# Half of the input tiles loaded a second time with features on the partitions, in place of their transposes

**Trace summary.** How to read it: one execution, slowest core, us unless ns; L and a number is a source line. 1 busy time by engine, 2 the same in 40 slices (tenths; PEclk the granted TensorE clock), 3 DMA queues, 4 the chain that set the end, 5 groups by cost and what they waited for, 6 DMA issues and landing times.

```text
span 1841.8 us, 22222 instructions; the slowest of 8 cores (1838.8 to 1841.8 us)
## 1 busy us (share of the span) xinstructions
PE 1798.3 (98%) x8576; PEld 824.4 (45%) x8576; DVE 470.6 (26%) x686; ACT 387.0 (21%) x574; POOL 124.8 (7%) x240
## 2 busy tenths in 40 slices
PE   3999999999999999999999999999999999999997
PEld 2544444444444444444444444444444444444443
DVE  4620455466621100211101112101101211101257
ACT  2432777756420000000000000000000000000014
POOL 0000110000000000000000000000000000000000
PEclk9999999999999999999999999999999999999999
DMA  9731783324664555454554555455555454554547
GB/s 239 218 50 27 123 126 47 60 65 128 160 114 70 79 82 74 75 80 69 79 82 69 79 82 74 74 75 75 79 82 75 74 80 69 79 81 69 81 83 249
DMA packets 42006, 169.38 MB, mean 92 GB/s; under 512 B 4784, under 2 KB 4912, under 8 KB 37424
## 3 DMA queue, kind: packets, MB, share of 16 engines
q0 software_dynamic: 33408, 121.65, 44.2%
q1 hardware_dynamic: 8496, 46.30, 8.1%
HBM read 274.89 MB, written 14.68 MB: 157 GB/s over the span
## 4 chain that ended last, share of the span: by engine, by line
PE 95%; DVE 2%; DMA 2%; issue 1%; ACT 1%; POOL 0%; DVEq 0%; ACTq 0%; POOLq 0%; SPq 0%
PE ps L476 48%; PE ps L505 23%; PE ps L441 5%; PE ps L430 5%; PE ps L366 3%; PE ps L357 3%; PE ps L392 3%; PE ps L408 3%; PE ps L372 1%; DMA wvb<-wv_pe 1%; PE ps L349 1%; DVE bn L556 1%; DMA xt<-x_tiles 1%; PE ps L418 0%; DMA wbf<-wd_pe 0%
## 5 line engine op out<-in xcount | busy, mean ns | idle before, releaser
L476 PE MATMUL ps<-qyh,wbf 128*128 128x512 bf16 x4096 | 885.0, 379 | 0.0
L476 PEld LDWEIGHTS ps<-qyh,wbf 128*128 128x128 bf16 x4096 | 400.7, 98 | 482.8
L505 PE MATMUL ps<-wbf,a_sb 128*128 128x512 bf16 x2048 | 442.8, 379 | 1.0 <-DMA wbf<-wd_pe 1.0
L836 ACT ACTIVATE silu<-ps 128x512 f32<-128x512 f32 x128 | 76.3, 597 | 1118.5 <-PE ps L476 1118.5
L505 PEld LDWEIGHTS ps<-wbf,a_sb 128*128 128x128 bf16 x2048 | 200.3, 98 | 242.9 <-issue 1.5
L680 DVE TENSOR_TENSOR a_sb<-silu,ps 128x512 bf16<-128x512 f32 x128 | 87.9, 687 | 784.8 <-PE ps L476 784.3
L335 POOL DMA_DIRECT2D wbf<-wgu_pe x128 | 67.5, 528 | 962.6 <-PE ps L476 632.7
L695 DVE TENSOR_TENSOR out_tm<-out_tm,ps 128x512 f32<-128x512 f32 x96 | 65.6, 684 | 217.7 <-PE ps L505 217.5
L441 PE MATMUL ps<-wob,qyh 128*128 128x512 bf16 x512 | 119.1, 379 | 1.0 <-DVE qyh L624 1.0
L430 PE MATMUL ps<-h1own,wqr 128*128 128x512 bf16 x384 | 113.9, 379 | 2.3 <-ACT zi L803 1.9
L774 ACT ACTIVATE pt<-ps 128x1024 bf16<-128x1024 f32 x104 | 106.5, 1024 | 24.8 <-PE ps L392 16.5
(11 more groups left out here) (64 smaller groups left out, 723.5 us busy)
## 6 DMA issues: line engine op xcount, KB each, us to landing
wbf<-wgu_pe POOLq DMA_DIRECT2D x128, 512.0 KB, 6.4
wbf<-wd_pe POOLq DMA_DIRECT2D x64, 512.0 KB, 6.3
xt<-x_tiles SPq DMA_DIRECT2D x15, 1024.0 KB, 10.1
wqr<-wq_pe POOLq DMA_DIRECT2D x16, 512.0 KB, 6.5
wob<-wo_t POOLq DMA_DIRECT2D x16, 512.0 KB, 20.3
xo<-x_tiles SPq DMA_DIRECT2D x8, 1024.0 KB, 7.8
x_out<-out_tm SPq DMA_DIRECT2D x14, 512.0 KB, 5.6
x2s<-row SPq DMA_DIRECT2D x6, 1024.0 KB, 9.8
```

The costliest lines, as they stand in the source:

```text
L476: mm = t.matmul(FP[n % 4][part], wbf[w % NRING].ap()[:, c * 128:(c + 1) * 128], _ap(qyh, ts * 8192 + c * 128, [[16384, 128], [2048, 4], [1 ...
L505: mm = t.matmul(bk, a_sb.ap()[:, ic * 1024 + tt * 128:ic * 1024 + (tt + 1) * 128], wbf[w % NRING].ap()[:, i * 512:(i + 1) * 512], start=(i ...
L836: a.activation(silu_t[n % 2].ap(), FP[n % 4][0], AF.Silu).then_inc(a_silu, 1)
```

**Old kernel.**

| What | Value |
|---|---|
| time, median of 3 | 1843.34 us (1843.19 to 1843.34) |
| profiled execution: its time / span of its slowest core | 1843.33 us / 1841.8 us |
| spans of the 8 cores | 1838.8 to 1841.8 us |
| mean granted clock of the 8 cores | 0.997 to 0.999 |
| busy share TensorE, VectorE, ScalarE, GpSimd | 98%, 26%, 21%, 7% |
| chain that ended last | TensorE 95%, VectorE 2%, DMA 2%, ScalarE 1% |
| TensorE idle until a normalised tile (line 349) | 25.0 us |
| DMA | 169.38 MB, mean 92 GB/s |

**Reference program.**

```python
# x (4, 2048, 2048); Wq, Wo (2048, 2048); Wk, Wv (512, 2048); gate_up (16384, 2048); down (2048, 8192)
def attention(x):                      # 16 heads of 128 over 4 key/value heads
    q, k, v = x @ Wq.T, x @ Wk.T, x @ Wv.T
    att = softmax(where(mask, q @ k.T / sqrt(128), -inf))   # window of 1024 and 4 sink positions
    return (att @ v) @ Wo.T
def ffn(h):
    gate, up = split(h @ w_gate_up.T)
    return (silu(gate) * up) @ w_down.T
x = x + layernorm(attention(layernorm(x)))   # layernorm: (x - mean) / sqrt(var + 1e-5)
x = x + layernorm(ffn(layernorm(x)))
```

**Change tried.** Tiles 8 to 15 are loaded twice, first as rows ("r") for the statistics alone and then from a second input that holds them with features on the partitions ("f"). The second input is made on the host by a transposition. ScalarE makes 1/std of each tile's rows and writes mean and 1/std (128 x 2) to memory; a second transfer reads them back to all 128 partitions (`mrb`). VectorE subtracts the mean from the feature layout and writes `h1oth` directly. 1/std is applied later: for values by ScalarE as a scale of each partition when it copies out of PSUM, for keys of tiles 8 to 15 by VectorE as a product with the broadcast scales. The transposes of tiles 8 to 15 and their copies are gone. There are seven load buffers in place of five; the two new ones lie where the first query weights go, so these are loaded after the last feature tile is used.

```diff
 
 K1 = []
 for _n0 in range(16):
-    K1 += [("t", _n0, 0), ("t", _n0, 1)]
+    if _n0 < 8:
+        K1 += [("t", _n0, 0), ("t", _n0, 1)]
     if _n0 <= 1:
         K1.append(("v", _n0, 0))
     elif _n0 >= 3:
...
 I1 = {e: i for i, e in enumerate(K1)}
 
 SERIAL = 2
-NXT = 5
+NXT = 7
+LOADS = [("r", n) for n in range(8)] + [(k, n) for n in range(8, 16) for k in "rf"]
+LX = {e: i for i, e in enumerate(LOADS)}
+
+AT = {("k", 0, 0): 8, ("k", 2, 0): 9, ("v", 7, 0): 10, ("v", 9, 0): 11,
+      ("k", 1, 1): 12, ("v", 10, 0): 13, ("v", 12, 0): 14, ("k", 1, 2): 15}
+
+
+def by_vector(e):
+
+    return e[0] == "k" and e[2] >= 2
+
+
 NK1 = len(K1)
 
 
...
+    xf_in = nc.dram_tensor("x_features", [8, 128, 2048], F32, kind="ExternalInput").ap()
...
+    mrs = nc.dram_tensor("mrs", [8, 256], F32)
...
     h1oth = A("h1oth", [128, 16384], BF16, R0)
     h1own = A("h1own", [128, 16384], BF16, R1)
     xt = ([A(f"xt{i}", [128, 2048], F32, R2 + 8192 * i) for i in range(3)]
-          + [A(f"xt{3 + i}", [128, 2048], F32, R6 + 10240 * i) for i in range(2)])
+          + [A(f"xt{3 + i}", [128, 2048], F32, R6 + 10240 * i) for i in range(2)]
+          + [A(f"xt{5 + i}", [128, 2048], F32, R5 + 8192 * i) for i in range(2)])
     h1t = [A(f"h1t{i}", [128, 2048], BF16, R2 + 24576 + 4096 * i) for i in range(2)]
+    mr = A("mr", [128, 16], F32, R6 + 8192)
+    mrb = A("mrb", [128, 2048], F32, R2 + 24576)
     wvb = A("wvb", [128, 8192], BF16, R3)
     wkb = A("wkb", [128, 8192], BF16, R3 + 16384)
     kf = A("kf", [128, 8192], BF16, R4)
...
     p_k1, p_s, p_y, p_z, p_c = S("p_k1"), S("p_s"), S("p_y"), S("p_z"), S("p_c")
     p_g, p_u, p_w, p_o = S("p_g"), S("p_u"), S("p_w"), S("p_o")
 
+    def kept(e):
+
+        if by_vector(e):
+            return v_k, sum(by_vector(f) for f in K1[:I1[e] + 1])
+        return a_k1, sum(not by_vector(f) for f in K1[:I1[e] + 1])
+
     def wq_used(h):
 
         if h < 4:
...
             q.dma_start(out=xt[0].ap()[:, 512 * j:512 * (j + 1)],
                         in_=x_in[0, :, 512 * j:512 * (j + 1)]).then_inc(d_x0[j], 16)
         q.dma_start(out=ident.ap(), in_=id16[:, :]).then_inc(d_id, 16)
-        for n in range(1, 16):
-            if n <= 3:
-                q.wait_ge(d_wv[n], 16)
-            if n >= NXT:
-                q.wait_ge(v_h1t, n - NXT + 1)
-            q.dma_start(out=xt[n % NXT].ap(), in_=x_in[n, :, :]).then_inc(d_xt[n % NXT], 16)
-            if n == 3:
+        for i in range(1, len(LOADS)):
+            kind, n = LOADS[i]
+            if i <= 3:
+                q.wait_ge(d_wv[i], 16)
+            if i >= NXT:
+                last_kind, m = LOADS[i - NXT]
+                if last_kind == "f":
+                    q.wait_ge(v_h1f, m - 7)
+                elif m < 8:
+                    q.wait_ge(v_h1t, m + 1)
+                else:
+                    q.wait_ge(v_bn6, m + 1)
+            if kind == "r":
+                q.dma_start(out=xt[i % NXT].ap(), in_=x_in[n, :, :]).then_inc(d_xt[i % NXT], 16)
+            else:
+                q.dma_start(out=xt[i % NXT].ap(), in_=xf_in[n - 8, :, :]).then_inc(d_xt[i % NXT], 16)
+            if i == 3:
                 q.dma_start(out=msk.ap(), in_=mk[:, :]).then_inc(d_msk, 16)
         q.wait_ge(p_c, 24)
         for s in range(8):
...
                 g.wait_ge(*wq_used(h - 4))
             g.dma_start(out=wqr[h % 4].ap(), in_=wq[h, :, :]).then_inc(d_wq[h % 4], 16)
 
-        g.wait_ge(p_k1, I1["t", 11, 1] + 1)
+        g.wait_ge(v_h1f, 8)
         for h in range(8):
             load_wq(h)
-        g.wait_ge(p_k1, I1["t", 15, 1] + 1)
+        g.wait_ge(v_k, 8)
         for c in range(8, 16):
             g.dma_start(out=wob[c].ap(), in_=wo[c, :, :]).then_inc(d_wo, 16)
         for h in range(8, 12):
...
             bk = bank(i % 8)
             bk_bf = ps_bf[:, 1024 * (i % 8):1024 * (i % 8 + 1)]
             if i >= 8:
-                t.wait_ge(a_k1, i - 7)
+                t.wait_ge(*kept(K1[i - 8]))
             if kind == "t":
                 if y == 0:
                     t.wait_ge(v_h1t, x + 1)
...
                     mm = t.transpose(bk_bf[:, c * 128:(c + 1) * 128],
                                      h1t[x % 2].ap()[:, (y * 8 + c) * 128:(y * 8 + c + 1) * 128], ident.ap())
             elif kind == "v":
-                t.wait_ge(a_k1, I1["t", x, 1] + 1)
+                if x < 8:
+                    t.wait_ge(*kept(("t", x, 1)))
+                else:
+                    t.wait_ge(v_h1f, x - 7)
                 src, at = (h1own, x) if x < 8 else (h1oth, x - 8)
                 for c in range(16):
                     if x == 0 and c % 4 == 0:
...
             elif kind == "k":
                 if y == 0:
                     t.wait_ge(d_wk[x], 16)
-                t.wait_ge(a_k1, I1["t", 4 * y + 3, 1] + 1)
+                if y < 2:
+                    t.wait_ge(*kept(("t", 4 * y + 3, 1)))
+                else:
+                    t.wait_ge(v_h1f, 4 * y - 4)
                 src, at = (h1own, y) if y < 2 else (h1oth, y - 2)
                 for c in range(16):
                     mm = t.matmul(bk, wkb.ap()[:, x * 2048 + c * 128:x * 2048 + (c + 1) * 128],
...
                 t.wait_ge(a_e, k - 1)
             if g == 0:
                 if kv == 0:
-                    t.wait_ge(a_k1, NK1 if s >= 4 else NK1 - 1)
+                    t.wait_ge(*kept(("q", 3, s // 4)))
+                    t.wait_ge(v_k, 8)
                 else:
                     c = 8 * (kv - 1) + 4 * (s // 4) + 3
                     t.wait_ge(a_r[c % 2], USE["c", c] + 1)
...
         v.bn_aggr(ST[k % 2][1].ap(), rows6).then_inc(v_bn2, 1)
 
     def vector_program(v):
+        def loaded(kind, n):
+            i = LX[kind, n]
+            v.wait_ge(d_xt[i % NXT], 16 * (i // NXT + (i % NXT != 0)))
+
         def x_stats(n):
             b6 = ST[n % 2][0]
-            if n >= 2:
+            if n >= 10:
+                v.wait_ge(v_bn2, n - 1)
+            elif n >= 2:
                 v.wait_ge(v_h1t, n - 1)
             for j in range(4):
                 if n == 0:
                     v.wait_ge(d_x0[j], 16)
                 elif j == 0:
-                    v.wait_ge(d_xt[n % NXT], 16 * (n // NXT + (n % NXT != 0)))
-                bn = v.bn_stats(b6.ap()[:, 6 * j:6 * j + 6], xt[n % NXT].ap()[:, 512 * j:512 * (j + 1)])
+                    loaded("r", n)
+                bn = v.bn_stats(b6.ap()[:, 6 * j:6 * j + 6],
+                                xt[LX["r", n] % NXT].ap()[:, 512 * j:512 * (j + 1)])
             bn.then_inc(v_bn6, 1)
-            aggregate(v, n, b6.ap())
+            if n < 8:
+                aggregate(v, n, b6.ap())
+            else:
+                v.wait_ge(v_bn6, n + 1)
+                v.bn_aggr(mr.ap()[:, 2 * n - 16:2 * n - 14], b6.ap()).then_inc(v_bn2, 1)
 
         def h1_rows(n):
             _, b2, rs, _ = ST[n % 2]
...
             v.tensor_scalar(h1t[n % 2].ap(), xt[n % NXT].ap(), b2.ap()[:, 0:1], rs.ap(),
                             ALU.subtract, ALU.mult).then_inc(v_h1t, 1)
 
+        def h1_features(n):
+            loaded("f", n)
+            v.wait_ge(d_mi[n % 2], 16 * ((n - 8) // 2 + 1))
+            v.tensor_tensor(_ap(h1oth, (n - 8) * 128, [[16384, 128], [1024, 16], [1, 128]]),
+                            _ap(xt[LX["f", n] % NXT], 0, [[2048, 128], [128, 16], [1, 128]]),
+                            _ap(mrb, 256 * (n - 8), [[2048, 128], [0, 16], [2, 128]]),
+                            ALU.subtract).then_inc(v_h1f, 1)
+
         for n in range(16):
             x_stats(n)
             if n < SERIAL:
                 h1_rows(n)
-            elif n > SERIAL:
+            elif SERIAL < n <= 8:
                 h1_rows(n - 1)
-        h1_rows(15)
+            elif n >= 10:
+                h1_features(n - 2)
+        h1_features(14)
+        h1_features(15)
+        for y in (2, 3):
+            for m in range(4):
+                e = ("k", m, y)
+                v.wait_ge(p_k1, I1[e] + 1)
+                v.tensor_tensor(kf.ap()[:, m * 2048 + y * 512:m * 2048 + (y + 1) * 512], bank(I1[e] % 8),
+                                _ap(mrb, 1024 * (y - 2) + 1, [[2048, 128], [2, 512]]),
+                                ALU.mult).then_inc(v_k, 1)
 
         def mask(u):
             p = ORD[UNITS[u][1]]
...
     def scalar_program(a):
         a.wait_ge(g_const, 1)
         a.activation(zi.ap()[:, 0:1], eps_sb.ap(), AF.Ln).then_inc(a_tab, 1)
+        def scale_out(n):
+
+            rs = ST[n % 2][2]
+            a.wait_ge(v_bn2, n + 1)
+            if n < 10:
+                a.wait_ge(v_h1t, n - 1)
+            a.activation(rs.ap(), mr.ap()[:, 2 * n - 15:2 * n - 14], AF.Ln, bias=eps_sb.ap(),
+                         scale=1.0).then_inc(a_ln, 1)
+            a.wait_ge(a_ln, n + 1)
+            a.activation(mr.ap()[:, 2 * n - 15:2 * n - 14], rs.ap(), AF.Exp, scale=-0.5).then_inc(a_rs, 1)
+            a.wait_ge(a_rs, n + 1)
+            a.dma_start(out=_ap(mrs, 256 * (n - 8), [[2, 128], [1, 2]]),
```

(28 more changed lines are left out.)

**Predicted.** TensorE, never idle in this stage from about 42 us, was taken as the bound: 1843.3 - 7.1 us of transposes = 1836.2 us if no new wait appears. Predicted 1836.4 us, range 1835.2 to 1840.0.

**Effect.** Slower: a run takes 3.8% more time than it did.

The kernel became slower: 1913.0 us in its profiled execution (slowest core 1911.4 us) against 1843.3 us before. Two more executions took 1913.8 and 1917.2 us; over all of them the ratio is 1.0385 (95% interval 1.037 to 1.040).

A forecast was written before the change was run, and what follows sets the result against it.

The forecast's parts named there:

- The saving, 8 x 0.89 = 7.1 us of transposes off TensorE's chain: First stage, TensorE: transposes of eight tiles leave its never idle chain, 0.89 us each, saving 7.1 us.
- The extra loads and buffers: First stage: thirteen loads landed by 70 us, tile 9 margin 1 us, query weights at about 125 us, wanted at 152.8: harmless.
- the read back is issued at 70.5 us and should land by 76 us, for an estimate of 2.5 us a hop unloaded and more under the traffic: Tile 8's scales through memory: they leave ScalarE at about 67.5 us; tile ready at about 80 us, wanted at 83.7.
- Later tiles have over 10 us: Feature tiles after tile 9: each was to be ready over 10 us before TensorE wants it.
- The other side that was named: Tiles 8 and 9: small transfers queue behind tile loads, 10.1 us each; tile 8 is 7 us late; about 1850 us.

**Why the prediction was wrong.**

The main cause of the 69.7 us lost: ScalarE waits, in the order of its program, for each of eight small writes of mean and 1/std, and each takes 7 to 21 us (124 us in all on the slowest core), most of it because its 128 pieces of 8 B go side by side into one kilobyte of memory. TensorE waits 63.8 us for the feature tiles that hang on them and then runs in part at its lower clock. With the eight writes left out and all loads and reads kept, the kernel took 1840.2 us; with the pieces put 512 B apart, and constants read back from elsewhere, it took 1851.9 us in place of 1913.0.

- **The saving, 8 x 0.89 = 7.1 us of transposes off TensorE's chain: right.** With the writes left out, the stretch from first keys to first queries fell from 93.5 to 91.3 us although 4.7 us of it were a wait and a slower clock at tile 9. That leaves 6.9 us saved.
- **The extra loads and buffers: right in the place, too small in the size.** The 8 MB more, the longer queue and the later query weights were to cost next to nothing, with a margin of 1 us at tile 9, named as the likeliest place of a stall. Without the writes they cost those 4.7 us at tile 9, and the kernel's 1840.2 us is just above the stated range even so. The step behind it is the pace of the loads: thirteen were to have landed by 70 us and the rows of tile 11 by 78 to 80 us. In the kernel before the thirteenth landed at 74.4 us, and in the kernel without the writes VectorE got the rows of tile 11 at 84.3 us. The queries followed the keys without a gap, so the later query weights were harmless, as forecast.
- **The step that failed: "the read back is issued at 70.5 us and should land by 76 us, for an estimate of 2.5 us a hop unloaded and more under the traffic".** The first write alone took 13.3 us (12.1 to 13.8 on the eight cores), the read went out at 78.9 us and its data was used at 92.1 us, where tile 8 was wanted at 81.5. No row of the profile before had such a transfer, so 2.5 us was not read from anything. For an idle machine it was fair: the last write with the pieces apart landed in 2.0 us. Two things were missing from it. Under the loads of that moment even the pieces apart took 9.1 us for the first write and 8.1 us for the first read. And side by side the write took 4 us more there, and about 9 us more at the median. The Trainium skill (DMA: Bandwidth & Descriptors, Anatomy of one DMA) puts the fixed cost of a transfer issued by GpSimd at about 2.0 us, most of it the receipt from the target memory. The shortest writes of the slowest cores here, issued by ScalarE, took 1.9 to 2.2 us, near that figure, and on other cores they went down to 1.3 us; these had pieces of 64 or 512 B or pieces apart. Side by side the shortest write on the slowest core took 6.9 us.
- **A second step that failed: "Later tiles have over 10 us".** It took the eight round trips as independent. ScalarE issues tile n's write, then waits for it ahead of the read, and only then comes to tile n + 1; a slow write moves all later ones. When GpSimd issued the reads and ScalarE did not wait, the kernel took 1873.6 us, 39 us less.
- **The other side that was named covers only a part.** It had each small transfer stand behind the tile loads for 10.1 us, at two tiles, 1850 us in all. That is near what the pieces apart gave: 9.1 and 8.1 us for the first write and read, 1851.9 us in all. So transfers of this kind do wait with the loads, and 16 pieces of 64 B or 128 pieces of 512 B still took about 7 us at the median. What it lacked is the excess of the pieces side by side, and that not two but all eight tiles paid. The Trainium skill (DMA: Bandwidth & Descriptors, Issuing engines are not separate DMA queues) says that transfers of SyncE, ScalarE and GpSimd share the same 16 engines and interleave. These 7 us beside loads that took 10 to 17 us agree with it, and so does the 15.5 us write with the reads moved to GpSimd's queue.
- **The clock was not counted at all.** Waits cost twice: in the four stretches of values at 114, 189, 200 and 210 us, each right after a wait, TensorE's granted clock was 0.54 to 0.58, and the values took 43.0 us where before they took 28.8.
- **What of the loss is not settled:** why pieces side by side are slow. A part of the excess lies behind the last piece: from there to the landing it took 4.6 us at the median, and 0.6 us with the pieces apart. The Trainium skill (DMA: Bandwidth & Descriptors, Specifications) has transfers under 512 B done by read-modify-write. By that alone 8 B pieces would be slow wherever they go, and the measurement says otherwise: 512 B apart they took 7.3 us, as fast as pieces of 512 B (7.0 us). The 16 pieces of 64 B, side by side in the same kilobyte, took 7.1 us. So many engines that each read and write back the same stretch would fit the runs only if that stretch is no longer than 64 B, and no run shows that mechanism, nor at what size between 8 and 64 B, or at what distance, the pieces stop hurting each other.

**What to carry to other kernels.**

A small transfer that goes out to memory and back is a chain link of its own: price it from a measured transfer of the same shape under the same load, not from its bytes, and do not write many 8 B pieces side by side: give each a place well apart from the others, or gather them into few larger pieces first. Neither was measured in a kernel that uses the values: what the gathering, or the reading back of scattered values, costs is open. Do not let an engine with other work wait in program order for such a transfer; issue the second half from an engine that has nothing else to do, which gave 39 us here, or put several tiles' work between the halves, which no run here tried. Then ask whether the waits are in a row: a margin per tile says nothing when each tile's trip starts only after the one before.

**What the runs showed of the hardware.**

- A write of 128 pieces of 8 B into one kilobyte took 16.5 us at the median under load and 6.9 and 9.4 us in the last two, when little else moved; the same pieces 512 B apart took 7.3 us, and 1.9 and 2.0 us in the last two.
- The first write of a core, always after the same loads, took 6.5 to 6.9 us in 16 pieces of 64 B, 9.1 to 9.9 us in 128 pieces of 512 B, 8.8 to 9.7 us in 128 pieces of 8 B 512 B apart, and 12.1 to 13.8 us in 128 pieces of 8 B side by side. Sixteen pieces in place of 128 save about 2.5 us; 128 pieces of 8 B side by side cost about 4 us more than apart. The 16 pieces of 64 B also lie side by side in one kilobyte, so that alone is not what costs.
- With pieces side by side a write can be unfinished with the engines at rest: none of the core's DMA engines moved anything from 185.95 to 190.8 us, and the write landed at 190.8.
- Such writes slow other transfers as well: the tile loads' 25.33 MB in 4176 packets held the 16 engines for 43.1% of the first 250 us with the pieces side by side and 31.8% with them apart; the feature loads took 21.3 against 16.0 us. From 70 to 80 us the engines were 1.00 busy and moved 184 GB/s with the pieces side by side, and 1.02 busy and 313 GB/s with them apart.
- With TensorE idle from 140 to 160 us its granted clock was 0.50, the 1.2 GHz level.
